# A hybrid of deformable convolution, top-32 attention and experts on one core: each mask split by columns between GpSimd and ScalarE, and tap matmuls in four row groups

## The chip, the core and the metric

The kernel runs on one core of a Trainium2 chip. The metric is the device time of one execution in microseconds (us). An engine is named as the profile names it: PE is TensorE (PEld its weight loads), DVE is VectorE, ACT is ScalarE, POOL is GpSimd, SP is SyncE.

## The reference

The input `x` is 8 x 64 x 56 x 56, float32: 8 images of 3,136 positions, 64 channels. Three blocks follow each other.

- A deformable convolution on the group-normalized input: for each of 16 channel groups and 9 taps a learned offset and mask; the value is sampled bilinearly at the offset position, weighted and summed; then an output projection, and `x` is added.
- Two layers of attention with 8 heads of 8 channels over 3,136 tokens for each of 8 images, and a top-k feed-forward. Only the 32 best scores of each query count:

```python
scores = einsum('bhqd,bhkd->bhqk', q, kk) * scale
vals, idx = top_k(scores, 32)
w = softmax(vals)
out = einsum('bhqk,bhqkd->bhqd', w, vg)      # vg: the 32 value rows at idx
```

- A mixture of 8 experts with the two best gates. After it the result is brought back to images.

## The kernel before

**Stages.** One after the other: `values_of` (group norm and values), `deformable`, a layer norm, and twice `project`, `heads`, `attention_out`, feed-forward and norms; at the end `experts`. The change touches `heads` (through `attend`, line 116 on) and `deformable` (line 836 on).

**Heads.** 64 heads (8 images x 8) in 8 turns of a hardware loop, 8 heads a turn, in each of 2 layers: 16 turns. A head has 25 tiles of 128 queries (the last has 64 rows), so a turn has 200 tiles and the whole 3,200. What a tile goes through:

- TensorE (`scores`, L291) makes a tile's 3,136 scores in four pieces of 896, 896, 896 and 448 columns, in pairs of PSUM banks. ScalarE (`keep`, L423) copies each piece to `S` in SBUF, a ring of `RING` = 8 tiles.
- VectorE (`part_top`, L512) takes the 8 largest of each of 28 blocks of 112 columns; between these of the next tile, `candidates` (L531 to L548) finds the 32nd largest score of the row, the threshold. `final` (L544) raises `found`. Every four tiles `collect` and `check` see whether the short list was enough; rarely `recount` (L584) and `search` (L600) go over the whole row. `checked` frees ring slots of `S` (`s_free`): ScalarE may start the tile eight later only then.
- The mask of a tile tells which scores lie below the threshold. GpSimd compares (`mask`, L234): 1.0 in fp8 where the score is less. Or ScalarE makes relu(threshold - score) in bf16 (`mask`, L432). Or VectorE compares (L554), for the last `EDGE` = 4 tiles of a turn. Who makes it is set for ten tiles by `MAKERS`: numbers 2 and 7 of ten go to ScalarE, all others to GpSimd. GpSimd's masks lie in `Z` (eight), ScalarE's in `ZA` (two); ten slots in all (`MASKS`), and `mask_freed` names the fill after which a slot is free (semaphore `e_mm`).
- TensorE (`fill`) recomputes scores with keys on the partitions, less each query's maximum (`shifted`, L329), and adds mask times -2^69 by matmuls against a diagonal (`masked`, L338), for a set of 4 tiles (512 queries) in 13 units of two key tiles. ScalarE takes the exponential of each unit (`exps`, L453, L456), and TensorE multiplies with the values (`values`, L374). `sums`, `fold` and `folded` (L464, L384, L471) bring out a set's sums and `sp` writes them.
- GpSimd also makes the shift parts of each set (`shift_parts`, L247 to L252) and copies the value rows of the next head (L258).

**The order of work** is a list made by hand, `works`: score pieces and fill units alternate, 0.8 units to a piece, 3.2 to a tile. Each item has one of `PAIRS_` = 3 pairs of banks, so TensorE may make item w + 3 when ScalarE has emptied item w. Both engines go through the list in order; a set is filled some five to nine tiles after its tiles are scored. ScalarE's mask of a tile stands in its queue after the last piece of the tile three later (`BEHIND`).

```python
PIECES = (2, 2, 2, 1)
...
for kind, x in works:
    if kind == "score":
        keep(x)
        if x % AP == AP - 1 and x >= AP * BEHIND and maker(x // AP - BEHIND) == "A":
            mask(x // AP - BEHIND)
        continue
    exps(x)
```

**Deformable stage.** The 56 rows are done in 14 chunks (`NCH`) of 4 rows, 224 columns, for 4 pairs of images (`PAIRS`). Offsets and masks come from `offsets` (L920, 27 groups of 4 matmuls of 32 output columns, in the four column groups of the array) through ScalarE (L968 to L981). VectorE makes hat products (`multiply`, L1017) and adds them into `tap`, 25 sums for 5 x 5 shifts (`add`, L1026). Rows 32 j to 32 j + 31 of `tap` belong to pair j: 2 images x 16 groups. A unit is one shift and one pair, 100 to a chunk: `taps` (L931) spreads the 32 rows to 128 channels by a matmul with `group` (128 rows, 96 of them zero for a pair), VectorE multiplies with the shifted values (`gather`, L1035), `out` (L942) multiplies with the output weights and accumulates in banks 6 and 7. Taps and gathers turn through four banks and four buffers, unit by unit; a matmul with zeros (L941) opens each accumulation. `finish` (L1046) adds bias and input. VectorE's steps for the next chunk (`prepare`) stand between the gathers.

## Time and profile before

| | |
|---|---|
| median of 3 runs | 29,346.96 us (29,338.96 to 29,350.89) |
| profiled execution | 29,345.8 us |
| its span, first to last instruction | 29,344.0 us |
| TensorE busy | 25,121.0 us (86%) |
| VectorE busy | 25,467.1 us (87%) |
| ScalarE busy | 22,890.5 us (78%) |
| GpSimd busy | 21,987.3 us (75%) |
| mean granted clock of TensorE | 0.929 of full speed |

The profile is of one execution. A row of a group gives line, engine, operation, what it writes and reads, shapes and count; then busy time in us and the mean duration of one in ns; then the idle time of the engine just before these instructions and what ended it. Busy time counts overlapped instructions once, so count times mean may be more. The granted clock (PEclk) is 1.00 at 2.4 GHz and 0.50 at 1.2 GHz; a window's value is a mean over both.

### The profile page before, as it was taken

The page shows a single profiled execution, that of the slowest core. Times are in us where ns is not written, and L with a number is a line of the kernel's source. Part 1 is how long each engine was busy: PE and PEld are TensorE (multiplying, and loading weights), DVE is VectorE, ACT ScalarE, POOL GpSimd, SP SyncE. Part 2 cuts the span into 40 slices and gives each one's busy share as a digit, 9 for nine tenths or more (in the row PEclk, how much of TensorE's full clock was granted, in tenths as well). Part 3 has the DMA queues.
Part 4 walks back from the last instruction along what each step waited for, and adds up shares of the span by engine and source line. Part 5 has one row for each costly group of instructions (what it writes and reads, how often), then busy time and mean ns, then how long its engine had stood idle before and what let it go on. Part 6 is the DMA issues. An engine that isn't in the chain of part 4 may idle for free. (4 is left out here: it accounts for less than half of the span.)

```text
span 29344.0 us, 609317 instructions
## 1 busy us (share of the span) xinstructions
PE 25121.0 (86%) x191144; PEld 11522.2 (39%) x191145; DVE 25467.1 (87%) x142697; ACT 22890.5 (78%) x28537; POOL 21987.3 (75%) x8074
## 2 busy tenths in 40 slices
PE   7979888988888888888858888888888888988858
PEld 5743333333333333333323333333333333333322
DVE  6869888998989998989778888898889898999875
ACT  2248888888888888888738888888888888888823
POOL 0039888988888898888718888898889888988800
PEclk8989999999999999999969999999999999999969
DMA  1010000000000000000110000000000000000011
GB/s 49 14 70 6 6 6 5 6 6 6 5 6 6 5 6 6 6 5 6 33 56 6 5 6 6 6 5 6 6 6 5 6 6 6 6 5 6 6 60 42
DMA packets 125766, 385.26 MB, mean 13 GB/s; under 512 B 24964, under 2 KB 83220, under 8 KB 110040
## 3 DMA queue, kind: packets, MB, share of 16 engines
q1 hardware_dynamic: 118968, 324.00, 3.4%
q8 instruction: 1544, 25.30, 0.4%
q14 instruction: 2822, 23.12, 0.3%
q10 hardware_dynamic: 2432, 12.85, 0.1%
HBM read 207.77 MB, written 129.00 MB: 11 GB/s over the span
## 5 line engine op out<-in xcount | busy, mean ns | idle before, releaser
L234 POOL TENSOR_SCALAR Z<-S,M 128x3136 uint8<-128x3136 f32 (+1 forms) x2512 | 20641.7, 8223 | 2861.2 <-PE banks L338 2509.6
L512 DVE MAX8 C<-S 128x8 f32<-128x112 f32 x89600 | 18942.3, 267 | 2211.7 <-ACT S L423 1588.9
L453 ACT ACTIVATE W<-banks 128x1024 f32<-128x1024 f32 (+1 forms) x9524 | 9792.2, 1029 | 1946.9 <-PE banks L338 1875.9
L423 ACT COPY S<-banks 128x896 f32<-128x896 f32 (+1 forms) x12800 | 10249.7, 820 | 1131.2 <-DVE C L512 529.3
L291 PE MATMUL banks<-K,Q 96*128 96x448 bf16 x22400 | 6484.6, 367 | 2061.8 <-ACT W L453 1375.7
L329 PE MATMUL banks<-Q,K 99*128 99x512 bf16 (+2 forms) x22550 | 6360.1, 366 | 906.8 <-ACT W L453 485.0
L374 PE MATMUL banks<-W,V 128*32 128x512 f32 (+1 forms) x45100 | 6779.5, 576 | 108.9 <-ACT W L456 78.9
L338 PE MATMUL banks<-NEG,Z 128*128 128x128 bf16 (+3 forms) x64350 | 6217.8, 222 | 0.0
L338 PEld LDWEIGHTS banks<-NEG,Z 128*128 128x128 fp8e4 (+1 forms) x64350 | 5034.2, 100 | 2027.5 <-issue 218.6
L329 PEld LDWEIGHTS banks<-Q,K 99*128 99x128 bf16 (+1 forms) x22550 | 1632.9, 99 | 5644.9 <-ACT S L423 2436.3
L338 PE MATMUL banks<-NEG,ZA 128*128 128x128 bf16 (+1 forms) x16100 | 3590.7, 223 | 0.0
L291 PEld LDWEIGHTS banks<-K,Q 96*128 96x128 bf16 x22400 | 1628.3, 100 | 4566.2 <-ACT S L423 2019.0
L539 DVE MAX8 M<-C 128x8 f32<-128x92 f32 x9600 | 2280.5, 238 | 1.6
L540 DVE MATCH_REPLACE8 C<-M,C 128x92 f32<-128x92 f32 x9600 | 2280.4, 238 | 0.0
L374 PEld LDWEIGHTS banks<-W,V 128*32 128x32 f32 x45100 | 1131.7, 110 | 1976.4 <-issue 1637.4
L432 ACT ACTIVATE ZA<-S,M 128x3136 bf16<-128x3136 f32 x640 | 1869.8, 2922 | 0.0
L338 PEld LDWEIGHTS banks<-NEG,ZA 128*128 128x128 bf16 (+1 forms) x16100 | 1612.0, 100 | 411.5 <-issue 52.0
L910 POOL MEMSET dc_tap<- 128x5600 f32 x14 | 66.7, 4767 | 1372.8 <-PE banks L931 1227.4
L384 PE MATMUL banks<-O,c_fold 128*9 128x512 f32 (+1 forms) x1804 | 895.9, 580 | 33.5 <-ACT O L464 31.7
L531 DVE MAX8 C<-C 128x8 f32<-128x140 f32 (+1 forms) x3200 | 921.1, 288 | 1.7
L968 ACT ACTIVATE dc_d<-banks,c_omb 128x224 f32<-128x224 f32 x378 | 169.1, 448 | 942.0 <-PE banks L920 940.4
L548 DVE TENSOR_SCALAR VI<-C,M 128x1 f32<-128x1 f32 (+1 forms) x3200 | 816.7, 255 | 0.6
(226 smaller groups left out, 16544.6 us busy)
## 6 DMA issues: line engine op xcount, KB each, us to landing
K<-k_parts SPq DMA_DIRECT2D x130, 147.0 KB
Q<-q_parts SPq DMA_DIRECT2D x130, 147.0 KB
q_parts<-pj_parts SPq DMA_DIRECT2D x24, 784.0 KB, 4.8
k_parts<-pj_parts SPq DMA_DIRECT2D x24, 784.0 KB, 8.2
V<-v_rows SPq DMA_DIRECT2D x130, 112.5 KB, 7.5
v_rows<-pj_vt SPq DMA_DIRECT2D x8, 1800.0 KB, 14.5
att<-OS SPq DMA_DIRECT2D x772, 18.0 KB
K<-k_parts SPq DMA_DIRECT2D x130, 98.0 KB
```

The source lines that it names most:

```text
L234: pool.tensor_scalar(mask_at(tile)[0:rows, :].bitcast(U8), m.S[0:rows, slot(tile), :], m.M8[0:rows, side(i), t, 31:32], None, ALU.is_lt).t ...
L291: mm = pe.matmul(bank[pair(score_at[a]) + j][0:rows, 0:CW], m.Q[0:ZERO_TO, side(i), 128 * t:128 * t + rows], m.K[0:ZERO_TO, side(i), at:at ...
L329: pe.matmul(bank[b + x // per][0:rows, at:at + w], m.K[0:MAX_AT + 3, side(i), 128 * k:128 * k + rows], m.Q[0:MAX_AT + 3, side(i), QW * g:Q ...
L338: mm = pe.matmul(bank[b + x // per][0:rows, at:at + cols], mask_at(NT * i + t)[:, 128 * k:128 * k + rows], m.NEG[:, 0:cols], start=False, ...
L374: mm = pe.matmul(psO[32 * (k % 4):32 * (k % 4) + 32, 0:w], m.V1[0:rows, side(i), k, :], m.W[0:rows, at, x // per, w * (x % per):w * (x % p ...
L423: act.copy(m.S[0:rows, slot(tile), at:at + CW * w].rearrange("p (a n) -> p a n", a=w), m.AB[0:rows, pair(score_at[a]):pair(score_at[a]) + ...
L432: act.activation(mask_at(tile)[0:rows, :], m.S[0:rows, slot(tile), :], ACT.Relu, bias=m.M8[0:rows, side(i), t, 31:32], scale=-1.0).then_in ...
L453: ins = act.activation(m.W[:, e % 4, 0:n_banks, :], m.AB[:, b:b + n_banks, :], ACT.Exp)
L512: ins = dve.max(m.C[0:rows, tile % 2, TOP_AT + k:RANKED:CHUNKS], m.S[0:rows, slot(tile), CHUNK * k:CHUNK * k + CHUNK])
L531: return dve.max(C[:, 0:8], C[:, LOW_AT:RANKED])
L539: steps.append(lambda r=r: chained(lambda: dve.max(top(r), few)))
L540: steps.append(lambda r=r: chained(lambda: dve.match_replace(few, top(r), few, LOW)))
```

## The change

Heads: `MAKERS` goes. Every tile's mask is made in two parts: GpSimd (VectorE for the last four tiles of a turn) compares columns 0 to 2431, ScalarE makes relu of columns 2432 to 3135. `Z` has ten slots of 2,432, `ZA` ten of 704. A fill waits for both; ScalarE's `mask` stands where it stood, now after every tile. `search` writes both parts.

Deformable stage: the unit becomes one shift for all four pairs. `group` keeps only the 32 rows that count for each pair, so the taps of pair j are a matmul of 32 rows, in row group j of the array, into bank j. VectorE gathers two pairs at a time, 448 columns. `g` has two buffers of four pairs. The matmul with zeros goes: the first matmul of each output bank starts the accumulation. The branch for far offsets, which this input does not take, follows. The core of the diff:

```diff
-MAKERS = "PPAPPPPAPP"
+FAR = 19
+SPLIT = 128 * FAR
...
+        def by_pool(tile):
+            return tile < TILES - EDGE
         def mask_at(tile):
+            return m.Z[:, tile % MASKS, :]
+        def last_mask_at(tile):
+            return m.ZA[:, tile % MASKS, :]
+        def mask_of(tile, k, rows):
+            if k < FAR:
+                return mask_at(tile)[:, 128 * k:128 * k + rows]
+            return last_mask_at(tile)[:, 128 * k - SPLIT:128 * k - SPLIT + rows]
         def masks_made(engine, tile):
+            engine.wait_ge(z_act, tile + 1)
+            if by_pool(tile):
+                engine.wait_ge(z_pool, tile + 1)
+            else:
+                engine.wait_ge(z_pool, TILES - EDGE)
+                engine.wait_ge(z_dve, tile + 1 - (TILES - EDGE))
...
-                pool.tensor_scalar(mask_at(tile)[0:rows, :].bitcast(U8), m.S[0:rows, slot(tile), :],
+                pool.tensor_scalar(mask_at(tile)[0:rows, :].bitcast(U8), m.S[0:rows, slot(tile), 0:SPLIT],
                                    m.M8[0:rows, side(i), t, 31:32], None, ALU.is_lt).then_inc(z_pool, 1)
...
-                act.activation(mask_at(tile)[0:rows, :], m.S[0:rows, slot(tile), :], ACT.Relu,
+                act.activation(last_mask_at(tile)[0:rows, :], m.S[0:rows, slot(tile), SPLIT:TOK], ACT.Relu,
                                bias=m.M8[0:rows, side(i), t, 31:32], scale=-1.0).then_inc(z_act, 1)
...
-                    if x % AP == AP - 1 and x >= AP * BEHIND and maker(x // AP - BEHIND) == "A":
+                    if x % AP == AP - 1 and x >= AP * BEHIND:
                         mask(x // AP - BEHIND)
...
-        g = sb("g", [128, 4, CC])
-        none = sb("none", [128, 512])
+        g = sb("g", [128, 2, PAIRS, CC])
...
+                def taps(n):
+                    c, i = divmod(n, NTAPS)
+                    ty, tx = TAPS[i]
                     if i == 0:
                         pe.wait_ge(summed, SUMS * (c + 1))
+                    if n >= 1:
+                        pe.wait_ge(gathered, HALVES * n)
+                    for j in range(PAIRS):
+                        own = slice(32 * j, 32 * j + 32)
+                        mm = pe.matmul(m.bank[j][:, 0:CC], m.group[own, :], tap[own, c % 2, ty, tx, :],
+                                       start=True, stop=True)
+                    mm.then_inc(spread, 1)
+                def out(n):
+                    c, i = divmod(n, NTAPS)
+                    for j in range(PAIRS):
+                        if j % 2 == 0:
+                            pe.wait_ge(gathered, HALVES * n + j // 2 + 1)
+                            if i == 0 and c >= 1:
+                                pe.wait_ge(added, PAIRS * (c - 1) + j + 2)
+                        mm = pe.matmul(out_bank(j), m.wout, g[:, n % 2, j, :], start=(i == 0 and j % 2 == 0),
+                                       stop=(i == NTAPS - 1 and j % 2 == 1))
+                        if j % 2 == 1:
+                            mm.then_inc(out_mm, 1)
...
+                for n in range(NTAPS * NCH):
+                    c, i = divmod(n, NTAPS)
+                    taps(n)
+                    if n >= 1:
+                        out(n - 1)
+                    if c + 2 < NCH and i >= 11:
+                        for r in range(2 * (i - 11), min(2 * (i - 11) + 2, R)):
+                            offsets(c + 2, r)
...
+                def gather(n, a):
+                    two = slice(2 * a, 2 * a + 2)
+                    if a == 0:
+                        dve.wait_ge(spread, n + 1)
+                    if n >= 2:
+                        dve.wait_ge(out_mm, HALVES * (n - 2) + a + 1)
+                    dve.tensor_tensor(g[:, n % 2, two, :].rearrange("p j (h w) -> p j h w", w=WID),
+                                      vp[:, two, c * CR + ty:c * CR + ty + CR, tx:tx + WID],
+                                      m.AB[:, two, 0:CC].rearrange("p j (h w) -> p j h w", w=WID), ALU.mult)\
                        .then_inc(gathered, 1)
...
+                    gather(n, 0)
+                    gather(n, 1)
                     if i == 1 and c >= 1:
                         finish(c - 1)
                     if c + 1 < NCH:
+                        for k in range(PAIRS * i, PAIRS * i + PAIRS):
+                            prepare(c + 1, k)
```

## Rows read from the trace of the kernel before

**Rows 1.** Engine windows (us, busy us of each engine, PEclk, DMA): deformable stage, then heads
```profile
400.00:800.00 400.00, 395.19 (x2451) 305.84 (x2450) 345.15 (x595) 105.62 (x139) 19.07 (x4) 1.00 0.05 15
...
5200.00:6400.00 1200.00, 1081.89 (x8668) 476.20 (x8667) 1090.81 (x6557) 1067.54 (x1307) 1083.40 (x397) 0.96 0.02 6
```

**Rows 2.** Groups of instructions by line, whole span: the three makers of masks
```profile
L234 POOL TENSOR_SCALAR Z<-S,M 128x3136 uint8<-128x3136 f32 (+1 forms) x2512 | 20641.7, 8223 | 2861.2 <-PE banks L338 2509.6 <-DVE M L544 351.2
...
L432 ACT ACTIVATE ZA<-S,M 128x3136 bf16<-128x3136 f32 x640 | 1869.8, 2922 | 0.0
...
L554 DVE TENSOR_SCALAR Z<-S,M 128x3136 fp8e4<-128x3136 f32 (+1 forms) x48 | 159.2, 3316 | 0.0
```

**Rows 3.** Waits, 5200 to 6400 us: who waited for whom, total us, times, longest
```profile
POOL Z L234 <- PE banks L338: 100.9, 26, 6.5
ACT W L453 <- PE banks L338: 89.9, 95, 3.8
...
DVE C L512 <- ACT S L423: 71.2, 68, 2.9
...
ACT S L423 <- DVE C L512: 11.3, 4, 3.5
```

**Rows 4.** Timeline of one mask on ScalarE: start us, us, engine, idle before it
```profile
5229.74 2.92 ACT L432 ACTIVATE ZA<-S,M 128x3136 bf16<-128x3136 f32 x1
...
5233.63 0.55 PE L291 MATMUL banks<-K,Q 96*128 96x448 bf16 x2 [2.27 <-ACT W L453]
...
5234.41 0.46 DVE L512 MAX8 C<-S 128x8 f32<-128x112 f32 x2 [1.75 <-ACT S L423]
```

**Rows 5.** Windows of 30 mask cycles: sum in the masks, next 8 us, rest
```profile
sum 87.50, PE 53.01 PEld 25.34 DVE 77.44 ACT 87.50 POOL 77.03; mean PE 1.77 PEld 0.84 DVE 2.58 ACT 2.92 POOL 2.57
...
5232.70:5240.70 8.00, 6.83 (x33) 2.16 (x34) 6.20 (x38) 6.09 (x8) 5.04 (x1) 0.79 0.01 2
...
sum 240.00, PE 200.16 PEld 76.47 DVE 192.11 ACT 196.31 POOL 203.80; mean PE 6.67 PEld 2.55 DVE 6.40 ACT 6.54 POOL 6.79
...
5240.70:5265.80 25.10, 24.84 (x205) 11.18 (x203) 22.44 (x136) 24.01 (x32) 24.74 (x10) 1.00 0.01 2
...
sum 814.00, PE 773.79 PEld 350.64 DVE 766.07 ACT 731.94 POOL 754.05; mean PE 25.79 PEld 11.69 DVE 25.54 ACT 24.40 POOL 25.13
```

**Rows 6.** The same windows, eviction copies of ScalarE alone (L423), same order
```profile
sum 87.50, ACT 3.27; mean ACT 0.11
...
sum 240.00, ACT 96.06; mean ACT 3.20
...
sum 814.00, ACT 381.42; mean ACT 12.71
```

**Rows 7.** Groups by line, whole span: narrower instructions on GpSimd and ScalarE
```profile
L249 POOL CAST P<-R 128x4 bf16<-128x4 f32 (+1 forms) x1792 | 396.8, 221 | 116.6
...
L981 ACT ACTIVATE dc_hx<-dc_hx,c_ones 128x2016 f32<-128x2016 f32 x14 | 27.5, 1961 | 0.0
```

**Rows 8.** Groups by line, 300 to 1500 us, the deformable stage in steady running
```profile
L1035 DVE TENSOR_TENSOR dc_g<-dc_vp,banks 128x224 f32<-128x224 f32 x1187 | 437.8, 384 | 166.0 <-PE banks L931 166.0
...
L1017 DVE TENSOR_TENSOR dc_prod<-dc_hy,dc_hx 128x1008 f32<-128x1008 f32 x212 | 254.5, 1200 | 0.0
L920 PE MATMUL banks<-dc_xn,c_omw 128*32 128x224 f32 x2560 | 187.5, 365 | 0.0
```

**Rows 9.** Timeline in the deformable stage: offset matmuls, then tap and out
```profile
605.71 0.59 PE L920 MATMUL banks<-dc_xn,c_omw 128*32 128x224 f32 x8
...
606.23 0.65 PE L931 MATMUL banks<-dc_tap,c_group 128*128 128x224 f32 x2
...
606.71 0.54 PE L942 MATMUL banks<-dc_g,c_wcv 128*128 128x224 f32 x2
...
607.46 0.54 PE L942 MATMUL banks<-dc_g,c_wcv 128*128 128x224 f32 x2
```

**Rows 10.** Groups by line, whole span: VectorE, 448 columns, one operand in PSUM
```profile
L1424 DVE TENSOR_TENSOR tail<-tail,banks 128x448 f32<-128x448 f32 x112 | 68.7, 617 | 115.8 <-PE banks L1357 115.5
```

More of the change, by code:

```diff
@@ L486, in _ @@
             for tile in range(max(TILES - BEHIND, 0), TILES):
-                if maker(tile) == "A":
-                    mask(tile)
+                mask(tile)
             sums(len(sets) - 1)
@@ L553, in mask @@
                         dve.wait_ge(e_mm, mask_freed(tile))
-                    dve.tensor_scalar(mask_at(tile)[0:rows, :], m.S[0:rows, slot(tile), :],
+                    dve.tensor_scalar(mask_at(tile)[0:rows, :], m.S[0:rows, slot(tile), 0:SPLIT],
                                       m.M8[0:rows, side(i), t, 31:32], None, ALU.is_lt, saturate=False).then_inc(z_dve, 1)
-                return steps + [final, doubt] + ([mask] if maker(tile) == "D" else [])
+                return steps + [final, doubt] + ([] if by_pool(tile) else [mask])
             def collect(i, g):
@@ L852, in deformable @@
         R = 3 * KP
-        UNITS = [(ty, tx, j) for ty in range(5) for tx in range(5) for j in range(PAIRS)]
-        NU = len(UNITS)
+        TAPS = [(ty, tx) for ty in range(5) for tx in range(5)]
+        NTAPS, HALVES = len(TAPS), PAIRS // 2
         HATS, FARS, MASKED, SUMS = 8, 4, 6, 18
@@ L922, in offsets @@
                     mm.then_inc(om_mm, 1)
-                def taps(u):
-                    c, i = divmod(u, NU)
-                    ty, tx, j = UNITS[i]
+                def taps(n):
+                    c, i = divmod(n, NTAPS)
+                    ty, tx = TAPS[i]
                     if i == 0:
                         pe.wait_ge(summed, SUMS * (c + 1))
-                    if u >= 4:
-                        pe.wait_ge(gathered, u - 3)
-                    pe.matmul(m.bank[u % 4][:, 0:CC], m.group[:, j, :], tap[:, c % 2, ty, tx, :],
-                              start=True, stop=True).then_inc(spread, 1)
-                def out(u):
-                    c, i = divmod(u, NU)
-                    j = UNITS[i][2]
-                    pe.wait_ge(gathered, u + 1)
-                    if c >= 1 and i < PAIRS:
-                        pe.wait_ge(added, PAIRS * (c - 1) + 2 * (i // 2) + 2)
-                    if i < PAIRS and j % 2 == 0:
-                        pe.matmul(m.bank[6 + j // 2][:, :], m.wout, none[:, :], start=True, stop=False)
-                    pe.matmul(out_bank(j), m.wout, g[:, u % 4, :], start=False,
-                              stop=(i >= NU - PAIRS and j % 2 == 1))\
-                      .then_inc(out_mm, 1)
+                    if n >= 1:
[16 more added lines that the diff above has]
+                            mm.then_inc(out_mm, 1)
                 for c in range(2):
@@ L948, in _ @@
                         offsets(c, r)
-                for u in range(NU * NCH):
-                    c, i = divmod(u, NU)
-                    taps(u)
-                    if u >= 2:
-                        out(u - 2)
-                    if c + 2 < NCH and i >= 44 and i % 2 == 0 and (i - 44) // 2 < R:
-                        offsets(c + 2, (i - 44) // 2)
-                out(NU * NCH - 2)
-                out(NU * NCH - 1)
+                for n in range(NTAPS * NCH):
[6 more added lines that the diff above has]
+                            offsets(c + 2, r)
+                out(NTAPS * NCH - 1)
             @block.scalar
@@ L1061, in prepare @@
                             add(c, k, part - 2)
-                for i in range(NU):
+                for i in range(PAIRS * NTAPS):
                     prepare(0, i)
-                for u in range(NU * NCH):
-                    c, i = divmod(u, NU)
-                    gather(u)
+                for n in range(NTAPS * NCH):
+                    c, i = divmod(n, NTAPS)
+                    gather(n, 0)
+                    gather(n, 1)
                     if i == 1 and c >= 1:
@@ L1248, in _ @@
                 for j in range(PAIRS):
-                    pe.matmul(m.bank[j][:, 0:CC], m.group[:, j, :], w[:, :], start=True, stop=True)\
+                    own = slice(32 * j, 32 * j + 32)
+                    pe.matmul(m.bank[j][:, 0:CC], m.group[own, :], w[own, :], start=True, stop=True)\
                       .then_inc(spread, 1)
@@ L2203, in program @@
             sbc("pair2", [128, 128])
-            sbc("group", [128, PAIRS, 128])
+            sbc("group", [128, 128])
             sbc("wcv", [128, 2, 128])
@@ L2213, in _ @@
                     sp.dma_start(m.pair2[:, :], c_pair2).then_inc(loaded, 16)
-                    sp.dma_start(m.group[:, :, :], c_group).then_inc(loaded, 16)
-                    sp.wait_ge(loaded, 32)
+                    for j in range(PAIRS):
+                        own = slice(32 * j, 32 * j + 32)
+                        sp.dma_start(m.group[own, :], c_group[own, j, :]).then_inc(loaded, 16)
+                    sp.wait_ge(loaded, 16 * (1 + PAIRS))
             transposed_blocks(nc, m, [(m.wval, value_w), (m.wout, out_w)])
```

41 lines of the change are left out of this document (12 added, 29 removed).

## The prediction

> **What bounds it now.** I read the windows of the engines first, then the waits, then one mask on the timeline, then the windows again, cut by what ScalarE does. The heads are 3,200 tiles (2 layers, 8 loop turns, 200 tiles each). Over 1,200 quiet us of them no engine is full: VectorE 91%, GpSimd and TensorE 90%, ScalarE 89% [rows 1]. So a share of busy time names no bound; the question is who stops whom. Three waits matter [rows 3]: ScalarE's exponentials wait for TensorE (89.9 us), VectorE's maxima for ScalarE's copies (71.2), GpSimd's masks for TensorE to free a mask slot (100.9). The last is slack: GpSimd has the tile's threshold in hand and waits for room, and the fill that needs the mask comes about two tiles later.
>
> The other two begin in one place. Every fifth tile is ScalarE's: its mask takes 2.92 us in one piece, during which no bank is emptied. TensorE, at most three work items ahead, stands 2.27 us, and VectorE 1.75 us [rows 4]. Thirty such cycles are cut into the mask, the 8 us after it and the rest [rows 5]; ScalarE's copies in each count the tiles: 480.75 us of copies for 150 tiles, 3.205 a tile [rows 6]. So the rest, 814 us, made 119 tiles, 6.84 us each; the 240 us after masks made 30, 8.0 us each. In the window shown after a mask the granted clock is 0.79, against 1.00 in the one shown of the rest: TensorE, having stood, ran part of it at 1.2 instead of 2.4 GHz. A tile costs 7.61 us on average (1,141.5/150). Of these ScalarE is busy 6.77 (6.19 without masks), VectorE 6.90, GpSimd 6.90, TensorE 6.85 (6.50 a tile in the rest, near full clock).
>
> **GpSimd's masks.** 8 in 10 tiles at 8.22 us [rows 2] become 10 in 10 at 2432/3136 of the columns. In proportion that is 6.38 us; with the 0.22 us of a 4-column instruction as a fixed part [rows 7] it is 6.42. Per tile 6.58 becomes 6.40, so its load goes from 6.90 to 6.72. Its ring still has ten slots, freed four at a time about every four tiles: four masks and the shift parts take 27 us of the 29 that four tiles will last, and the fill needs them two tiles after. I cost GpSimd at nothing, under cover of those two tiles (14 us); were the cover gone, the path would be its 6.72 us a tile, still under the others.
>
> **ScalarE's masks.** 640 of 2.92 us [rows 2] become 3,200 of 704 columns. From 2,016 columns with a bias (1.96 us) to 3,136 (2.92) a column costs 0.858 ns, so 704 cost 0.84 us; plain proportion gives 0.66, the lower end; instructions in a row overlap by some 0.1 us, so I take 0.76 [rows 2, 7]. Behind this mask on the same queue stand the next exponential and copy, and behind those TensorE's next item; but 0.76 us is less than the three items (about 2.7 us) that TensorE may run ahead. The mask waits for the tile's threshold and for a slot: both came in time for all 640 (idle before them 0.0) [rows 2], and its place, three tiles behind the score, stays. ScalarE's load becomes 6.19 + 0.76 = 6.95 us a tile.
>
> **VectorE and TensorE.** VectorE's masks at the end of the loop turns go from 48 of 3,136 columns to 64 of 2,432, 3% more columns on 159 us in all [rows 2]: 5 us, inside the 830 below. The rare second search gets two short instructions more: nothing. TensorE loads the same 25 x 4 mask squares a set, some as bf16 instead of fp8; both kinds exist now. The semaphore waits of a fill become two or three, all long satisfied. Memsets and DMAs of the heads keep their sizes but for 3%.
>
> **What goes, and what is late next.** Gone is the 2.92 us piece with the 8 us tail. Left alone is the pace of the rest, 6.84 us, to which 0.76 comes. Two bounds: if nothing of it is absorbed, 7.60 us, and the heads gain 0.01 x 3,200 = 32 us; if no engine ever waited, the pace is ScalarE's 6.95, with VectorE's 6.90 beside it, a gain of 0.66 x 3,200 = 2,110. Between: in the rest TensorE is the busiest, 773.79 of 814 us, and ScalarE idles 10% largely behind it [rows 5], so most of a short ScalarE piece falls where it would have waited. The pace there is 0.34 above the busiest engine's 6.50. The same loss above 6.95 gives 7.29; I add 0.06 since two engines are then within 1%. Forecast: 7.35 us a tile, -0.26 x 3,200 = **-830 us**.
>
> **The deformable stage.** Now TensorE is at 99% and VectorE at 86% [rows 1]: 1,187 gathers in 1,200 us, 1.01 us a unit, 101 us a chunk of 100 [rows 8]. VectorE is busy 87 us of it, 36.9 in gathers of 0.369. After: 50 gathers of 448 columns; the nearest row with an operand in PSUM has 0.617 us [rows 10], so 30.9. That leaves 81 us of work, and waits in the few taps that carry no other VectorE work (the first, third and last of 25); I take 89 a chunk. TensorE must stay under VectorE: a full tap is two gathers and two products, 1.23 + 2.40 = 3.63 us. On TensorE the eight instructions of a tap now stand in four row groups. No row shows row groups; eight in four column groups take 0.59 us [rows 9], eight full ones 1.5, since a pair of tap and a pair of out matmuls together recur every 0.75 us (606.71 to 607.46). With 0.59, out 1.5 and two offset groups 1.18 it is 3.27 us, below 3.63. I take the column groups' figure, as the work is as narrow. All four banks are now one round: the taps wait for both gathers before them, and the out matmuls queue behind; under VectorE's 2.4 us of products this is hidden, in the bare taps it is the wait counted above. Gone are 56 zeroing matmuls of 512 columns on the same full TensorE, which the switch to VectorE's pace swallows; added are three small DMAs at the start (about 1.3 us). Thirteen chunks x 12 us, less the start: **-150 us**; bounds -30 (groups one after another: 1.5 + 1.5 + 1.18 = 4.2 us in 14 taps of 25) and -200.
>
> A rule against this part: the Trainium skill, "TensorEngine Tiling (Array Packing)", section "Tiling Modes", says that a change of tiling mode drains the array. The pair of tap matmuls right behind offset matmuls takes 0.65 us where the pairs after it take 0.54 [rows 9]: 0.11 a change agrees with a short drain. By the rule two more changes a tap would make TensorE's 3.27 some 3.5, still under 3.63.
>
> **Sum.** 29,345.8 (profiled execution; 1.2 us below the median of the runs) - 830 - 150 = 28,366. A measurement of this kernel can tell about 0.2%, 59 us, from no change.
>
> **Rivals.**
> *ScalarE pays in full* (0.22): what it is given it cannot hide, 7.5 to 7.6 us a tile. For it: the exponentials wait for TensorE in short pieces all over the cycle, perhaps by the order of work and not by pace. 7.60 gives 29,346 - 32 - 150 = 29,164; the case spans 28,720 to 29,200.
> *Floor* (0.11): small pieces are absorbed wholly, 7.1 us a tile, -1,630 - 170: 27,545. Against it: once a head VectorE must finish its check before ScalarE may start the tile eight later (11.3 us of waits in 1,200 [rows 3]), and that stays.
> *Slower: ScalarE keeps its waits* (0.10). They are 7.61 - 6.77 = 0.84 us a tile; if all stay, 6.95 + 0.84 = 7.79: +576 - 150, 29,772. The place is the copy and exponential queued behind the mask, each with a TensorE item behind it. It decides above 0.71 us of waits a tile, where the heads lose the 150 that the other stage gains. Against it: 0.23 us of these are the tail after the large mask ((8.0 - 6.84) x 0.2), whose cause goes.
> *The clock* (0.02). If each small mask left a tail like the large one (1.16 us), 6.84 + 0.76 + 1.16 = 8.76 us a tile: about 32,900. Against it: the stop seen before a fall is 2.27 us, three times the new mask [rows 4, 5]. The Trainium skill, "TensorE: Matmul & The Clock Gate", section "A second HAM failure mode: psum-queue depth-cycling", reports short idles between groups of matmuls enough to swing the clock. By that rule this rival holds; in the rest, where TensorE idles 5% in short pieces, the window shown has 1.00, which speaks against it.
> *GpSimd's time does not follow its columns* (0.01): 8.22 + 0.32 = 8.54 us a tile: 32,170.
>
> **Chances.** Forecast case, 7.2 to 7.5 us a tile: 0.48. With full payment (0.22) and floor (0.11) faster has 0.81. Within 0.2%: 0.06, between full payment and kept waits. Slower: 0.10 + 0.02 + 0.01 = 0.13. The range goes from the upper half of the floor case, 27,650, to just short of no change, 29,300: what is outside is half of the floor, 0.06, and slower, 0.13.
>
> **What would show it.** Right: 3,136 GpSimd masks of 6.4 us, 3,200 ScalarE masks near 0.84; ScalarE 93 to 95% busy in a quiet 1,200 us window, the waits of exponentials well below 90 us, the granted clock near 1.00 instead of 0.96; GpSimd lower with more waiting for slots; in the deformable stage VectorE over 90%, TensorE's share below it, a gather of about 0.62 us. Wrong: exponentials waiting 90 us or more in such a window; a clock below 0.96; VectorE's maxima waiting as long as before; tap matmuls of 1.5 us a group of eight.

## The result, and the profile after

The changed kernel takes 28,258.97 us (median of 4 runs, 28,250.89 to 28,263.43), the one before 29,348.92 (4 runs): ratio 0.9629, 95% interval 0.9612 to 0.9645, 3.7% faster. The forecast was 28,366 us. The profiled execution is the one of 28,263.43 us; its span is 28,261.7, its mean granted clock 0.950 (before 0.929).

First I cut both spans into stages: the deformable stage from the first tap matmul to the last `finish`, the heads from the first to the last score copy of ScalarE in each layer.

| us | before | after | difference |
|---|---|---|---|
| deformable stage | 1,379.8 | 1,139.9 | -239.9 |
| heads, both layers | 25,062.7 | 24,209.0 | -853.7 |
| all else | 2,901.5 | 2,912.8 | +11.3 |
| TensorE at 1.2 GHz within the heads, counted from the clock records | 2,652 | 1,277 | |

**Windows of the engines** after: deformable stage, then heads without a recount, then the window of [rows 1].
```profile
400.00:800.00 400.00, 349.71 (x2949) 241.80 (x2948) 384.91 (x484) 125.07 (x167) 23.84 (x5) 0.98 0.06 18
2000.00:2800.00 800.00, 734.30 (x6062) 325.59 (x6062) 755.70 (x4584) 767.17 (x1005) 747.32 (x303) 1.00 0.02 6
5200.00:6400.00 1200.00, 1056.77 (x8631) 468.33 (x8624) 1107.67 (x6560) 1091.33 (x1428) 1036.38 (x418) 0.97 0.02 6
```
The stretch from 2000 to 2800 us before:
```profile
2000.00:2800.00 800.00, 720.83 (x5845) 318.25 (x5838) 723.59 (x4374) 712.28 (x873) 724.65 (x263) 0.96 0.02 6
```
And the same two stretches for the block maxima alone, before and after: 28 of them make a tile.
```profile
2000.00:2800.00 800.00, 624.82 (x2951) 0.96 0.02 6
```
```profile
2000.00:2800.00 800.00, 667.00 (x3094) 1.00 0.02 6
```
That is 105.4 tiles before and 110.5 after: 7.59 and 7.24 us a tile. In the deformable stage TensorE falls from 99% to 87% and VectorE rises from 86% of that window [rows 1] to 96%: the bound has changed sides. In this stretch of the heads ScalarE is at 96%, VectorE 94%, GpSimd 93%, TensorE 92%, and the granted clock is 1.00. It is the best stretch and not the rule: from 2000 to 3200 us, still without a recount, ScalarE has 94%, the clock 0.99, and a tile takes 7.38 us (7.59 before); from 5200 to 6400 us, with five recounts after and two before, ScalarE has 91% and the clock is 0.97.

So I compared the heads tile by tile, each tile with the same one of the other trace, from the starts of the maxima. "Around a recount" is from three tiles before each of the 76 recounts to nine after it; "turn ends" are the first 8 and last 11 tiles of a turn.

| tiles | number | us a tile, before and after | gain, us | VectorE idle ahead of its maxima, us |
|---|---|---|---|---|
| quiet | 2,202 | 7.59, 7.26 | 733 | 1,514, 897 |
| around a recount | 778 | 8.37, 8.23 | 105 | 479, 366 |
| turn ends | 219 | 8.48, 8.43 | 12 | 219, 167 |

The time at 1.2 GHz goes the same way: in quiet tiles from about 1,230 to 180 us, in the others from about 1,460 to 1,140.

**Groups by line**, whole span, after: the masks (L242, L440, L561), and what keeps and reads the scores.
```profile
L242 POOL TENSOR_SCALAR Z<-S,M 128x2432 uint8<-128x2432 f32 (+1 forms) x3136 | 20136.8, 6429 | 2374.8 <-PE banks L346 2008.8 <-DVE M L551 366.0
L519 DVE MAX8 C<-S 128x8 f32<-128x112 f32 x89600 | 19349.4, 283 | 1430.4 <-ACT S L431 728.9 <-issue 667.5
L431 ACT COPY S<-banks 128x896 f32<-128x896 f32 (+1 forms) x12800 | 10292.7, 820 | 1011.3 <-issue 812.2 <-PE banks L299 143.2
L461 ACT ACTIVATE W<-banks 128x1024 f32<-128x1024 f32 (+1 forms) x9524 | 9782.7, 1027 | 682.4 <-PE banks L346 597.7 <-PE banks L382 16.3
...
L440 ACT ACTIVATE ZA<-S,M 128x704 bf16<-128x704 f32 (+1 forms) x3200 | 2880.8, 900 | 177.2 <-DVE M L551 177.2
...
L561 DVE TENSOR_SCALAR Z<-S,M 128x2432 fp8e4<-128x2432 f32 x64 | 143.0, 2235 | 61.7 <-PE banks L346 61.7
```
The maxima, copies and exponentials, before:
```profile
L512 DVE MAX8 C<-S 128x8 f32<-128x112 f32 x89600 | 18942.3, 267 | 2211.7 <-ACT S L423 1588.9 <-issue 575.8
...
L423 ACT COPY S<-banks 128x896 f32<-128x896 f32 (+1 forms) x12800 | 10249.7, 820 | 1131.2 <-DVE C L512 529.3 <-PE banks L291 422.3 <-issue 127.6
L453 ACT ACTIVATE W<-banks 128x1024 f32<-128x1024 f32 (+1 forms) x9524 | 9792.2, 1029 | 1946.9 <-PE banks L338 1875.9 <-PE banks L374 16.3
```
VectorE's idle time ahead of its maxima falls from 2,211.7 to 1,430.4 us, 781 of the 854 that the heads gained; of that, the wait for ScalarE's copies falls from 1,588.9 to 728.9. So the gain passes through VectorE. (In after_again, the same kernel profiled once more, the idle time is 1,431.2 us.) The spacing of tiles on VectorE, worked out from the starts of its maxima, says the same: the median is 7.14 us before and 6.71 after, and 6.70 is the lower quartile of both, the time that a tile takes on VectorE when nothing stops it. More than half of the tiles now run at VectorE's own pace.

**Waits** in the quiet stretch after (answering to [rows 3]; 800 us, not 1,200):
```profile
POOL Z L242 <- PE banks L346: 41.5, 27, 4.3
...
DVE C L519 <- ACT S L431: 24.6, 35, 2.2
...
DVE C L519 <- issue: 17.7, 8, 2.2
ACT W L461 <- PE banks L346: 17.5, 32, 0.9
```
The exponentials' wait is 17.5 us in these 800, and 28.6 from 5200 to 6400 us, against 89.9 there before [rows 3].

**Timeline** of one mask part on ScalarE after (answering to [rows 4]):
```profile
2202.00 0.87 ACT L440 ACTIVATE ZA<-S,M 128x704 bf16<-128x704 f32 x1
...
2202.78 1.00 ACT L461 ACTIVATE W<-banks 128x1024 f32<-128x1024 f32 x1
...
2203.68 0.88 ACT L431 COPY S<-banks 128x896 f32<-128x896 f32 x1
...
2203.84 0.55 PE L299 MATMUL banks<-K,Q 96*128 96x448 bf16 x2 [0.58 <-ACT W L461]
```
The part lasts 0.87 us and occupies 0.78, up to the next start; TensorE stands 0.58 us behind it, not 2.27.

**The deformable stage** after, groups in 300 to 1300 us (answering to [rows 8]), then one full tap on the timeline (to [rows 9]):
```profile
L1047 DVE TENSOR_TENSOR dc_g<-dc_vp,banks 128x448 f32<-128x448 f32 x604 | 348.5, 623 | 37.4 <-PE banks L940 37.4
...
L1027 DVE TENSOR_TENSOR dc_prod<-dc_hy,dc_hx 128x1008 f32<-128x1008 f32 x217 | 252.9, 1212 | 0.0
L940 PE MATMUL banks<-dc_tap,c_group 32*128 32x224 f32 x2408 | 202.4, 406 | 89.6 <-DVE dc_g L1047 84.3
```
```profile
701.11 2.33 DVE L1027 TENSOR_TENSOR dc_prod<-dc_hy,dc_hx 128x1008 f32<-128x1008 f32 x2
...
701.26 0.66 PE L940 MATMUL banks<-dc_tap,c_group 32*128 32x224 f32 x8 [0.93 <-DVE dc_g L1047]
...
701.85 1.78 PE L951 MATMUL banks<-dc_g,c_wcv 128*128 128x224 f32 x8
703.35 1.15 DVE L1047 TENSOR_TENSOR dc_g<-dc_vp,banks 128x448 f32<-128x448 f32 x2
...
704.41 2.33 DVE L1036 TENSOR_TENSOR dc_tap<-dc_tap,dc_prod 128x1008 f32<-128x1008 f32 x2
704.55 0.31 PEld L940 LDWEIGHTS banks<-dc_tap,c_group 32*128 32x128 f32 x8 [0.46 <-DVE dc_g L1047]
```
Eight taps take 0.66 us; VectorE goes from a pair of products (L1027) to the next pair of additions (L1036), with two gathers between, in 3.30 us without a gap, and TensorE waits for it. In steady running the first gathers of two chunks stand 82.9 us apart, 101.1 before; the last chunk is shorter, 59.5 us after and 77.4 before, and the mean over all is 1,139.9/14 = 81.4.

### The profile page after: what moved, and what is told of

Its sections match the earlier page's. It is cut to its first block and busy times, and to the rows that moved or that the text cites. A ratio compares the mean times of both kernels' runs of the same rounds, so it can differ in the third digit from the quotient of the medians.

```text
span 28261.7 us, 613843 instructions
## 1 busy us (share of the span) xinstructions
PE 24194.4 (86%) x191088; PEld 10947.9 (39%) x191089; DVE 25259.9 (89%) x142022; ACT 23386.4 (83%) x31097; POOL 21452.1 (76%) x8698
## 3 DMA queue, kind: packets, MB, share of 16 engines
q10 hardware_dynamic: 2432, 12.85, 0.1%
## 5 line engine op out<-in xcount | busy, mean ns | idle before, releaser
L242 POOL TENSOR_SCALAR Z<-S,M 128x2432 uint8<-128x2432 f32 (+1 forms) x3136 | 20136.8, 6429 | 2374.8 <-PE banks L346 2008.8
L519 DVE MAX8 C<-S 128x8 f32<-128x112 f32 x89600 | 19349.4, 283 | 1430.4 <-ACT S L431 728.9
L431 ACT COPY S<-banks 128x896 f32<-128x896 f32 (+1 forms) x12800 | 10292.7, 820 | 1011.3 <-issue 812.2
L382 PE MATMUL banks<-W,V 128*32 128x512 f32 (+1 forms) x45100 | 6439.1, 551 | 113.3 <-ACT W L464 78.9
L346 PEld LDWEIGHTS banks<-NEG,Z 128*128 128x128 fp8e4 x61142 | 4125.4, 98 | 1875.3 <-issue 65.8
L346 PE MATMUL banks<-NEG,Z 128*128 128x128 bf16 (+1 forms) x61142 | 4773.0, 219 | 0.0
L440 ACT ACTIVATE ZA<-S,M 128x704 bf16<-128x704 f32 (+1 forms) x3200 | 2880.8, 900 | 177.2 <-DVE M L551 177.2
L546 DVE MAX8 M<-C 128x8 f32<-128x92 f32 x9600 | 2448.4, 255 | 1.6
L346 PE MATMUL banks<-NEG,ZA 128*128 128x128 bf16 (+2 forms) x19308 | 1677.3, 222 | 0.0
L346 PEld LDWEIGHTS banks<-NEG,ZA 128*128 128x128 bf16 (+1 forms) x19308 | 1391.9, 102 | 478.0 <-issue 53.4
L547 DVE MATCH_VALUE_LOAD C<-M,C 128x8 f32 x9600 | 846.0, 88 | 1.7
```

The costliest lines, as they stand in the source:

```text
L242: pool.tensor_scalar(mask_at(tile)[0:rows, :].bitcast(U8), m.S[0:rows, slot(tile), 0:SPLIT], m.M8[0:rows, side(i), t, 31:32], None, ALU.is ...
L346: mm = pe.matmul(bank[b + x // per][0:rows, at:at + cols], mask_of(NT * i + t, k, rows), m.NEG[:, 0:cols], start=False, stop=(j == len(set ...
L382: mm = pe.matmul(psO[32 * (k % 4):32 * (k % 4) + 32, 0:w], m.V1[0:rows, side(i), k, :], m.W[0:rows, at, x // per, w * (x % per):w * (x % p ...
L431: act.copy(m.S[0:rows, slot(tile), at:at + CW * w].rearrange("p (a n) -> p a n", a=w), m.AB[0:rows, pair(score_at[a]):pair(score_at[a]) + ...
L440: act.activation(last_mask_at(tile)[0:rows, :], m.S[0:rows, slot(tile), SPLIT:TOK], ACT.Relu, bias=m.M8[0:rows, side(i), t, 31:32], scale= ...
L519: ins = dve.max(m.C[0:rows, tile % 2, TOP_AT + k:RANKED:CHUNKS], m.S[0:rows, slot(tile), CHUNK * k:CHUNK * k + CHUNK])
```

## The experiments

The theory: ScalarE's long mask was what stopped TensorE and VectorE, and many short parts are mostly absorbed; the deformable stage became VectorE's because row groups freed TensorE. The rivals: GpSimd's relief made the gain; ScalarE pays for its parts on the path; the wider gathers, not the row groups, made the stage shorter.

**heads_only**: the change without its deformable half, 4 runs.


> The change of the heads alone, the deformable stage as before. If the two parts add up, as the two profiles say (heads 854 us shorter, deformable stage 240 us), it takes 28,490 to 28,520 us, 0.971 of the kernel before. If the deformable stage had also changed what follows it (it leaves other memory addresses and another clock), the sum does not close and it lies over 50 us away from that.


28,428.36 us (28,415.75 to 28,442.19; ratio 0.9689, 0.9672 to 0.9705). The deformable stage is as before, 1,379.9 us. The heads are 24,126.6 us, 82 shorter than in the change, with the same code of the heads. The total lies 62 us below the expected range, in the branch where the two halves do not simply add; the last section comes back to it.

**conv_only**: the other half alone, 4 runs.


> The kernel before with the deformable half of the change alone. In the traces this half is worth 240 us (1,379.8 to 1,139.9) and the heads' half 936 us (heads alone: 25,063 to 24,127), while both together made 1,084 us: about 84 us do not add. Theory A, that the two halves touch nothing of each other and the heads merely run a little slower or faster from one program to another (placement of data or of code): here the stage gives 240 us and the heads stay at 25,063 +-30: 29,105 (29,075 to 29,140), and the 84 us are the other program's. Theory B, that the new deformable stage, or what it changes in the program ahead of the heads, costs the heads 84 us whatever their code: heads 25,147, the whole about 29,190 (29,160 to 29,220).


29,078.93 us (29,071.93 to 29,084.17; ratio 0.9904, 0.9889 to 0.992). The stage has 1,139.9 us, as in the change. The heads, with the old code, have 25,028.3, 34 less than before. So theory B, that the new stage costs the heads something, has the wrong sign here. Theory A is nearer, and the total lies in its range; its bound of 30 us for the heads was too small.

**rot_pieces**: the kernel before, with ScalarE's whole mask of every fifth tile cut into four pieces, one behind each copy of a score; GpSimd's masks stay as they were. 4 runs.
```diff
...
-                act.activation(mask_at(tile)[0:rows, :], m.S[0:rows, slot(tile), :], ACT.Relu,
+                ins = act.activation(mask_at(tile)[0:rows, cols], m.S[0:rows, slot(tile), cols], ACT.Relu,
...
-                    if x % AP == AP - 1 and x >= AP * BEHIND and maker(x // AP - BEHIND) == "A":
-                        mask(x // AP - BEHIND)
+                    y = x - AP * BEHIND - AP + 1
+                    if y >= 0 and maker(y // AP) == "A":
+                        mask(y // AP, y % AP)
...
```


> The kernel before, with ScalarE still making the masks of every fifth tile whole, but each in four pieces of 784 columns, one behind each of the four score copies of a tile. Theory of the long piece: the 2.92 us piece and the slow stretch behind it cost the heads; in pieces of about 0.95 us they go, less 0.1 to 0.15 us a tile for the fixed part of three more instructions: 500 to 800 us faster than before. Rival, GpSimd's relief: the gain came from GpSimd's load falling from 6.90 to 6.72 us a tile; here it stays, so no gain, 29,300 to 29,700 us.


28,897.4 us (28,894.85 to 28,923.44; ratio 0.9847, 0.983 to 0.9863): 444 us faster than before, short of the expected 500 to 800 and far from the rival's nothing.
```profile
L517 DVE MAX8 C<-S 128x8 f32<-128x112 f32 x89600 | 18894.7, 266 | 1841.4 <-ACT S L423 1175.0 <-issue 632.2
...
L434 ACT ACTIVATE ZA<-S,M 128x784 bf16<-128x784 f32 x2560 | 2468.2, 966 | 0.0
```
The heads gain 428 us although ScalarE now spends 598 us more on masks (2,468.2 against 1,869.8 [rows 2]). So the length of the piece counts, and GpSimd is not needed for this half of the gain. The other half, 426 us, this run does not divide between an even spread over all tiles and GpSimd's shorter masks; pool_load below speaks against the latter.

**bunched**: the change, with the parts of three tiles made in a row, every third tile. 10 runs.
```diff
-                    if x % AP == AP - 1 and x >= AP * BEHIND:
-                        mask(x // AP - BEHIND)
+                    if x % (3 * AP) == 3 * AP - 1 and x >= 3 * AP:
+                        for tile in range(x // AP - 2 - BEHIND, x // AP - BEHIND + 1):
+                            mask(tile)
...
```


> The kernel after, with ScalarE's parts of three tiles made in a row behind every third tile (about 2.4 us in one go) in place of one part behind each. The work of every engine is the same. Theory of the long piece: TensorE and VectorE stand again at each, the clock falls again, and 500 to 1,100 us come back: 28,760 to 29,360 us. Rival, GpSimd's relief: nothing comes back, 28,200 to 28,350 us.


29,360.94 us (29,337.31 to 29,377.01; ratio 1.0007, 0.9997 to 1.0016); heads 25,303.3 us.
```profile
2000.00:2800.00 800.00, 716.80 (x5722) 315.05 (x5722) 715.19 (x4323) 726.49 (x949) 706.81 (x290) 0.96 0.02 7
```
```profile
L520 DVE MAX8 C<-S 128x8 f32<-128x112 f32 x89600 | 18907.6, 265 | 2437.3 <-ACT S L431 1879.7 <-issue 515.1
```
The same instructions, the same columns, the same GpSimd masks: only ScalarE's order differs, and 1,100 us are gone, with VectorE's wait for copies at 1,879.7 us. All three pictures of before are back: the waits, the clock of 0.96, and 2,789 us at 1.2 GHz. One thing is mixed in: the oldest of the three parts comes two tiles later than in the change. But in this trace no wait is put down to ScalarE's masks (L440), so the later parts seem never to have been late. GpSimd's relief, which is all here, gives nothing by itself.

The size of the piece needs care. Three parts in a row take 2.33 us, against 2.81 for the whole mask before and 0.78 for one part (medians from 2000 to 10000 us, to the start of the next instruction), and TensorE's longest stop in such a piece or within 2.5 us of its end has a median of 1.64 us, against 2.27 and 0.23 (0.61 behind the pieces of rot_pieces). So 2.33 us, still less than the 2.7 us of three items that the prediction lets TensorE run ahead, brings back the time of before.

**after_again** and **pool_load**: the change once more, and with one small copy more on GpSimd before each mask. 4 runs each.
```diff
...
+                pool.tensor_copy(m.X[0:rows, tile % MASKS, :], m.M8[0:rows, side(i), t, 24:32])
                 pool.tensor_scalar(mask_at(tile)[0:rows, :].bitcast(U8), m.S[0:rows, slot(tile), 0:SPLIT],
...
```


> The kernel after, unchanged, beside the others on this chip. Its first profile has VectorE's short instructions some 13 ns longer than in every other kernel (block maximum 283 against 265 to 267 ns) and heads 82 us longer than the same heads with the old deformable stage. If that is the chip, the durations here are 265 and the heads about 24,130 us, the total 28,180; if it is the kernel, they are 283 again, the heads 24,209 and the total 28,260.

> The kernel after, with one more short instruction on GpSimd ahead of each of its masks (a copy of 8 columns, about 0.2 us), which brings its load from 6.72 back to about 6.9 us a tile. Theory of the long piece: GpSimd has slack, so the time is that of the kernel after, within 60 us. Rival, GpSimd's relief: 0.2 x 3,200 = 640 us come back.


28,255.1 (28,252.3 to 28,262.5) and 28,252.69 us (28,245.24 to 28,260.6); ratios 0.9627 and 0.9628, each +-0.0016. after_again falls between its two theories: its block maxima have 267 ns, and its heads still 24,210.7 us. pool_load:
```profile
2000.00:2800.00 800.00, 734.60 (x6074) 326.16 (x6067) 755.99 (x4586) 766.91 (x1007) 762.83 (x414) 1.00 0.02 6
```
GpSimd is busy 762.83 us in the place of 747.32, and the time does not move: in the change it has slack.

**act_few**: ScalarE's part is 8 columns wide; the last 696 columns of every tile stay unmasked. 2 runs.
```diff
-                act.activation(last_mask_at(tile)[0:rows, :], m.S[0:rows, slot(tile), SPLIT:TOK], ACT.Relu,
+                act.activation(last_mask_at(tile)[0:rows, 0:8], m.S[0:rows, slot(tile), SPLIT:SPLIT + 8], ACT.Relu,
```


> The kernel after, with ScalarE's part of each mask cut to its first 8 columns, so that most of the last 704 columns stay unmasked: what the 704 columns cost. The instruction goes from 0.90 to about 0.3 us. If all of it is on the path, 0.6 x 3,200 = 1,900 us faster than after; if VectorE and TensorE then set the pace (6.9 us a tile or 6.5 and their waits), 700 to 1,200 us; if it was hidden, under 200.


27,856.73 us (27,844.34 to 27,869.12, 2 runs; ratio 0.9492, 0.9473 to 0.9511), 398 below the change.
```profile
L519 DVE MAX8 C<-S 128x8 f32<-128x112 f32 x89600 | 18846.0, 267 | 1122.3 <-ACT S L431 554.1 <-issue 538.9
...
L440 ACT ACTIVATE ZA<-S,M 128x8 bf16<-128x8 f32 (+1 forms) x3200 | 1017.0, 318 | 197.9 <-DVE M L551 197.9
```
Each part is 582 ns shorter, 1,864 us in all, and 398 of them show: 21%. It fell between two expected branches, under 200 us (hidden) and 700 to 1,200 (VectorE and TensorE then set the pace). So four fifths of what the 696 columns take on ScalarE do not show in the time. Nor is 6.84 us, the prediction's pace of the rest, one that the heads could hold without these columns: with them gone a quiet tile still takes 7.17 us (7.26 in the change; the other half of the gain lies around recounts, 8.23 to 7.98), and the idle time ahead of ScalarE's copies grows from 1,011.3 to 1,704.1 us, 863.1 of it a wait for VectorE's maxima. The unmasked scores change the data a little: 81 recounts in place of 76, 17 us of work more.

**far20** and **late2**: one size each. `FAR` 20 gives ScalarE 576 columns; `LATE` 2 lets VectorE begin its check of four tiles one tile earlier. 4 runs each.
```diff
-FAR = 19
+FAR = 20
```


> The kernel after with the split one block of 128 columns later: GpSimd compares 2,560, ScalarE rectifies 576. ScalarE is the busiest (96% in quiet stretches): 128 columns less are 0.11 us a tile, 350 us if it alone sets the pace, about half of that if VectorE (94%) takes over: 27,900 to 28,150. GpSimd goes to 7.05 us a tile beside a pace of 7.24; if it becomes the bound, nothing is gained or up to 200 us lost.


```diff
-LATE = 3
+LATE = 2
```


> The kernel after, with LATE = 2: VectorE checks a group of tiles one tile earlier, so ScalarE gets slots of the score ring one tile earlier. If ScalarE's stops before its copies at these points (about 810 us in the heads after) are on the path, 200 to 600 us faster than after: 27,650 to 28,060. If VectorE has no time to give, since it is 94% busy itself, ScalarE only waits elsewhere, and the time is within 60 us of after, 28,200 to 28,320.


far20: 28,138.93 us (28,131.41 to 28,147.62; ratio 0.9589, 0.9573 to 0.9605), -116 on the change. late2: 28,083.56 (28,078.09 to 28,101.08; 0.9571, 0.9555 to 0.9587), -172 on the change (28,255.1; its other series has 28,258.97). ScalarE's copies waited 812.2 us for what the profile calls issue, at slots that VectorE's check frees; in late2:
```profile
L431 ACT COPY S<-banks 128x896 f32<-128x896 f32 (+1 forms) x12800 | 10283.6, 819 | 749.1 <-PE banks L299 538.5 <-issue 161.6
```
650 us of that wait are gone under its name, but most of it returns as a wait for TensorE (143.2 us in the change, 538.5 here): all the idle time ahead of the copies falls from 1,011.3 to 749.1 us, by 262, and 172 reach the time. The gain lies in quiet tiles (7.26 to 7.18 us); around recounts a tile takes 8.24 us, in the change 8.23. Both gains are of the size by which programs with equal code of the heads differ (last section), so each alone is not safely its edit's.

**late2_far20**: both, 5 runs.


> Two edits of the change together: LATE 2 in place of 3 (VectorE begins the check of four tiles one tile earlier) and the split at 2,560 columns in place of 2,432 (ScalarE's part 576 columns). Alone they took 172 and 116 us off the change. Theory, that they act on different losses (the first on ScalarE's wait for freed slots once in four tiles, the second on ScalarE's load a tile): they add, about -290 us, 27,965 (27,930 to 28,010). Rival, that both feed one slack (ScalarE either works or waits, and what one edit frees the other finds free): no better than the better of the two, 28,050 to 28,100. GpSimd is 98% busy in quiet windows at this split, so a third outcome is that it becomes the bound where checks come earlier: above 28,100.


27,930.8 us (27,922.29 to 27,936.17; ratio 0.9512, 0.9499 to 0.9525): 1.2% below the change (0.9512/0.9627 = 0.988), the fastest kernel of the study that leaves nothing out.
```profile
2000.00:2800.00 800.00, 742.34 (x6142) 330.07 (x6142) 765.41 (x4655) 765.21 (x1018) 788.84 (x304) 1.00 0.02 6
```
```profile
L519 DVE MAX8 C<-S 128x8 f32<-128x112 f32 x89600 | 18883.4, 267 | 1166.8 <-ACT S L431 840.3 <-issue 289.7
```
The two gains add as far as can be told (288 expected, 324 measured), as if one acted on the check and the other on the load. The rival, that both feed one slack, is missed by 119 us, which is less than the scatter between programs, so this is likely and not settled. GpSimd is now 98.6% busy from 2000 to 2800 us, so more columns there would probably cost time; that was not run.

**full_rows** and **narrow_gathers**: the change, with the taps over all 128 rows; or with VectorE's gathers pair by pair. One run each. full_rows also loads the 128-row weights at the start.
```diff
...
-                        own = slice(32 * j, 32 * j + 32)
-                        mm = pe.matmul(m.bank[j][:, 0:CC], m.group[own, :], tap[own, c % 2, ty, tx, :],
+                        mm = pe.matmul(m.bank[j][:, 0:CC], m.group3[:, j, :] if j < 3 else m.pair2[:, :], tap[:, c % 2, ty, tx, :],
...
```


> The change with one edit in the deformable stage: the tap matmuls take all 128 rows again (96 of them zero), in a unit of four pairs and with wide gathers as in the change. It tells how much of the 240 us that the deformable stage gained (1,379.8 to 1,139.9 us) comes from the row groups. In the change the eight tap instructions of a shift take 0.66 us; eight full ones take about 1.5. Theory: TensorE was the bound before and row groups are what frees it: TensorE needs 71.2 us of the 81.4 us of a chunk now, 25 x 0.84 = 21 us more make it 92 us, so it is the bound again: stage 14 x 92 = 1,290 us, 140 to 160 us longer than in the change, the whole about 28,400 to 28,430. Rival: the wide gathers and the fewer units do it, and the narrower matmuls matter little, because TensorE has room: stage below 1,170 us, the whole within 30 us of the change's 28,257.


```diff
...
-                    dve.tensor_tensor(g[:, n % 2, two, :].rearrange("p j (h w) -> p j h w", w=WID),
...
+                    for j in (2 * a, 2 * a + 1):
+                        ins = dve.tensor_tensor(g[:, n % 2, j, :].rearrange("p (h w) -> p h w", w=WID),
...
```


> The change with one edit in the deformable stage: VectorE gathers each pair by itself, 224 columns, four instructions a shift in place of two of 448 columns; the row groups stay. If VectorE's work is the bound after the change, every us of it shows: four of 0.369 us are 1.48 us a shift against 1.15 us for the two wide ones in the change, 0.33 x 350 = 115 us, so the stage goes from 1,139.9 to about 1,255 us and the whole to about 28,370. Rival: TensorE or the semaphores between the two set the pace and VectorE has room: the stage stays within 20 us of 1,140.


full_rows: 28,429.65 us, stage 1,313.6, 174 us longer than in the change where 140 to 160 were expected.
```profile
300.00:1300.00 1000.00, 977.10 (x6500) 833.00 (x6498) 844.74 (x1042) 264.88 (x370) 49.41 (x11) 0.99 0.05 15
```
```profile
L1047 DVE TENSOR_TENSOR dc_g<-dc_vp,banks 128x448 f32<-128x448 f32 x522 | 300.1, 616 | 153.7 <-PE banks L940 153.7
```
TensorE is the bound again at 98%, and the gathers wait for taps. 174 of the 240 us hang on the row groups; the rest of the rebuilding gives 66 without them.

narrow_gathers: 28,387.91 us, stage 1,181.8, 42 longer and not 115.
```profile
L1047 DVE TENSOR_TENSOR dc_g<-dc_vp,banks 128x224 f32<-128x224 f32 x1160 | 369.4, 379 | 38.7 <-PE banks L940 38.7
```
Busy time over count is 0.318 us a gather here and 348.5/604 = 0.577 for two pairs after; 1,400 x (0.318 - 0.289) = 42 us, the whole difference. VectorE's work shows one for one, as the theory said; only my price of 0.369 us was that of gathers with waits between them [rows 8]. The whole came out near the forecast of this run by accident, for the heads were 79 us longer than in the change.

## Why the prediction was right, and where not

**Which case.** The time is 107 us below the forecast, inside its range and its case. The deformable stage gave 90 us more than forecast, the heads 24 more, and the rest of the program took 11 more. Two terms were wrong in size, and the one of the heads came out close by an offset.

**GpSimd's masks**: 6.42 us forecast, 6.43 measured; its load is 747.32/110.5 = 6.76 us a tile, forecast 6.72. That it costs nothing is borne out by pool_load. One sign missed: its waits for mask slots did not grow but fell, from 2,509.6 [rows 2] to 2,008.8 us.

**ScalarE's masks**: 0.84 us forecast (0.76 of occupancy), 0.90 on average measured (0.78 in the one on the timeline). ScalarE's load in the quiet stretch, 767.17/110.5 = 6.94 us a tile, is the forecast 6.95. The overlap of 0.1 us that the prediction takes off stands in none of its rows; the timeline after shows it (0.87 against 0.78). Full payment is excluded by the result, and by act_few, where a fifth shows. The waits of the masks themselves were put at nothing and are 177.2 us, all at the last two tiles of the turns. That TensorE's run-ahead of 2.7 us covers a piece is not what protects it: bunched's 2.33 us are shorter too, and lose everything.

**The pace of the heads**: -830 forecast, -854 measured, but the close sum hides an offset. In quiet tiles the pace fell by 0.33 us (7.59 to 7.26), not by 0.26; over all tiles it fell by 853.7/3,200 = 0.27. The step that failed is that the quiet gain holds for all 3,200 tiles: around recounts a tile gained 0.13 us and at the turn ends 0.06. That VectorE's recounts and searches, and the start and end of a turn, hold up the others there as before is my reading; no run changed them. A second reading would be that ScalarE's waits for freed slots ate the gain, but all the idle time ahead of its copies fell, from 1,131.2 to 1,011.3 us, and grew by only some 30 us around recounts. I also named ScalarE as the engine that sets the floor. It has the higher share, but the spacing shows VectorE at its 6.70 us in over half of the tiles, and the idle time that fell was VectorE's.

**The clock**: from 2000 to 2800 us it went from 0.96 to 1.00, as forecast; in the window of [rows 1] from 0.96 to 0.97 only, with five recounts in it. The Trainium skill, "TensorE: Matmul & The Clock Gate", section "A second HAM failure mode: psum-queue depth-cycling", would have short idles between groups of matmuls swing the clock. With stops of 0.58 us, and TensorE idle 8% of the quiet stretch in short pieces, the clock there stays at 1.00: idles as short as these did not swing it here.

**The deformable stage**: -150 forecast with bounds -30 and -200, -240 measured: outside. A chunk in steady running takes 82.9 us where 89 was forecast. The step that failed is the 8 us of waits that I added to 81 us of VectorE's work. From 300 to 1300 us the gathers wait 37.4 us, 3.1 us a chunk: this is 4.9 of the 6 us. The rest is the work itself, VectorE's busy share (961.34 of 1,000 us) x 82.9 = 79.7 us in place of 81, for instructions in a row overlap (a gather 0.577 us of busy time against the 0.617 of [rows 10]). The gain is 101.1 - 82.9 = 18.2 us a chunk in place of 12. The bound of -200 has no working in the prediction; it stands for some 85.6 us a chunk and so for 4.6 of waits, still too many. Right were the side of the bound, and the taps: 0.59 us forecast for eight, 0.66 measured.

By the Trainium skill, "TensorEngine Tiling (Array Packing)", section "Tiling Modes", each change of mode drains the array. The trace allows a short one: the eight output matmuls take 1.78 us behind row groups on the timeline after, and in full_rows, where the taps are full, this:
```profile
601.02 1.68 PE L951 MATMUL banks<-dc_g,c_wcv 128*128 128x224 f32 x8
```
That is 0.10 us, and VectorE covers it. It is an upper bound and not shown to be the drain: the first of the eight takes 0.46 us in place of 0.35, and so does the first full tap behind output matmuls in 70 of 106 cases of full_rows, where the mode does not change.

## What to carry to other kernels

Where several engines are near 90% and hand on in short queues, a long stretch in which one of them does not serve the others can be the loss: cut the work of a helping engine into small pieces, one per round and not three in a row. Do not take the run-ahead of the engine behind it as the size that is safe: here 0.78 us was, and 2.33 us with 2.7 us of run-ahead was not. Find the engine of the path by whose idle time falls and by the spacing of its rounds, not by the highest busy share. When a bound moves to an engine whose work is all in a row, price it by busy time over count of rows that run back to back, and do not add waits that belonged to the old bound. Count a gain over all rounds, the disturbed ones too, and not in the best stretch.

## What was not expected of the hardware

**Equal code of the heads, other times.** The heads' time depends on the rest of the program:

| the heads' code | program | heads, us |
|---|---|---|
| new | heads_only | 24,126.6 |
| new | full_rows | 24,201.4 |
| new | the change, and again | 24,209.0, 24,210.7 |
| new | narrow_gathers | 24,288.3 |
| old | before | 25,062.7 |
| old | conv_only | 25,028.3 |

The change's own program repeats within 2 us, but programs spread over 160 us, 0.7% of the heads. The two halves of the change alone are worth 913 and 278 us, together 1,191, and the change 1,090. Counted from the traces, VectorE's gaps of over 1.2 us ahead of a block maximum are 20 a loop turn in heads_only, 23 in the change, 32 in narrow_gathers; a quiet tile with a check takes 8.24, 8.26 and 8.77 us in these three, the other quiet tiles 6.93, 6.94 and 6.81. The cause is open; no run here moved code or data alone. So differences of some 100 us between two programs that each ran as one build, far20's 116 and late2's 172 among them, are not safely the edit's; rot_pieces, bunched, act_few and late2_far20 stand well clear of it, and full_rows and narrow_gathers are read by their stage alone.

**Time at the low clock is no price by itself.** act_few has 1,789 us at 1.2 GHz in the heads and is 398 us faster than the change with its 1,277.

**Recorded lengths can differ between executions.** In the profiled execution of the change the block maxima have 283 ns, in after_again 267 as before, at the same time in total. So 15 ns more or less in the mean of a short instruction say nothing about a kernel.
